# Two banks for the transposed probabilities of window attention, the text layers in the shared bank, and the values straight from rows staged twice

## What was changed

- `tp` has two banks. Both halves of a quarter's transposes are issued at the head of the slot, and the second waits for the copy of the same half of the quarter before, not for the copy of the first half.
- The bank `tx` is gone. The text layers' three products go through `gp`, and the read-outs of them move on ScalarE and VectorE to the heads of the slots. Part of a layer's end (`HALF`, `CAND`) moves from VectorE to GpSimd and to the row after; the ReLU of the hidden part is a new operation on ScalarE. The layer's sum moves from the first slot to the second.
- The V product, its copy `vf` and the transposes of `vf` are gone. GpSimd stages each window twice, side by side, and TensorE multiplies each pair of twins, as stationary operand, with `wv`, which gives the values with tokens on partitions at once. The bias of V is taken through the projection in the opening and added to the projection's bias (`bo_v`).
- ScalarE's order in a slot: reciprocals, both copies of transposes, the copies from `gp`, the exponential, then the K copy or the second read-out of V.
- Rows 0 and 1 stand ahead of the loop over rows on the engines that loop.

```diff
@@ -341,10 +341,14 @@
     return rows[:, :, c0:c0 + nw * width].rearrange("p i (w j) -> p w i j", w=nw)
-def window_view(t, part):
+def window_view(t, part, twin=None):
     _, n, i0, _, nw, w0, j0, width = part
-    v = t.rearrange("p (w i j) -> p w i j", w=NW, i=WS)
+    if twin is not None:
+        t = t.rearrange("p (w t m) -> p w t m", w=NW, t=2)[:, :, twin, :]
+        v = t.rearrange("p w (i j) -> p w i j", i=WS)
+    else:
+        v = t.rearrange("p (w i j) -> p w i j", w=NW, i=WS)
     return v[:, w0:w0 + nw, i0:i0 + n, j0:j0 + width]
...
             return core.sb(ctx, f"at{blk}_{name}", shape, dt)
-        xw = sb("xw", [P, 2, ROW])
+        xw = sb("xw", [P, 2, 2 * ROW])
         qf = sb("qf", [P, 2, ROW + C - WN])
         kf = sb("kf", [P, 2, ROW])
         km = sb("km", [P, 2, NW, NH * WN])
-        vf = sb("vf", [P, NW, 2 * WN])
         vb = sb("vb", [2 * WN, 2, NW, NH * 32])
         e = sb("e", [P, 4, 2, NH * WN])
         mx = sb("mx", [P, 2, 2 * NH])
@@ -384,9 +387,8 @@
         oc = sb("oc", [P, ROW])
         po = sb("po", [P, 2, ROW])
         scores = core.ps(ctx, f"at{blk}_scores", [P, 2, 2, 512])
-        tp = core.ps(ctx, f"at{blk}_tp", [P, 512])
+        tp = core.ps(ctx, f"at{blk}_tp", [P, 2, 512])
         op = core.ps(ctx, f"at{blk}_op", [P, 512])
-        tx = core.ps(ctx, f"at{blk}_tx", [P, 512])
         gp = core.ps(ctx, f"at{blk}_gp", [P, 512])
         def schedule(emit_prep, emit_slot, finish, eng, unrolled=False):
...
@@ -399,11 +401,12 @@
                     for q in range(4):
                         emit_slot(k, j, c, q)
             rows(0)
+            rows(1)
             if unrolled:
-                for k in range(1, NW - 2):
+                for k in range(2, NW - 2):
                     rows(k)
             else:
-                with eng.Fori(1, NW - 2) as k:
+                with eng.Fori(2, NW - 2) as k:
                     rows(k)
             rows(NW - 2)
             rows(NW - 1)
...
@@ -432,9 +441,10 @@
             @block.gpsimd
             def _(pool):
                 def stage(k, j, c):
-                    pool.wait_ge(v_mm, CREDIT + BC + c + 1 - 2)
+                    pool.wait_ge(vt_mm, CREDIT + 2 * (BC + c + 1 - 2))
                     for part in window_parts(shifted, j, k):
-                        last = pool.tensor_copy(window_view(xw[:, j, :], part), image_view(xn, j, part))
+                        for twin in range(2):
+                            last = pool.tensor_copy(window_view(xw[:, j, :], part, twin), image_view(xn, j, part))
                     last.then_inc(staged, 1)
                 def residual(k, j, c):
...
                 def text_steps(k, s):
                     base = layer_base(k)
+                    if s == 0 and layer_before(k) is not None:
+                        b = layer_before(k)
+                        pool.wait_ge(text.step, CREDIT + b + text.INVERT)
+                        pool.tensor_scalar(text.inv[:, 0:TT], text.inv[:, 0:TT], 0.5, None, ALU.min).then_inc(text.step, 1)
+                        pool.wait_ge(text.step, CREDIT + b + text.HALF)
+                        pool.tensor_tensor(text.sq[:, :], text.sq[:, :], text.inv[:, 0:TT], ALU.add).then_inc(text.step, 1)
+                        pool.wait_ge(text.step, CREDIT + b + text.CAND)
+                        pool.tensor_tensor(text.xc[:, :], text.sq[:, :], text.inv[:, TT:2 * TT],
+                                           ALU.mult).then_inc(text.step, 1)
                     if base is None and not last_norm(k):
                         return
                     b = TL * text.STEPS if base is None else base
-                    if s == 0:
+                    if s == 1:
                         pool.wait_ge(text.step, CREDIT + b)
                         pool.tensor_tensor(text.x[:, :], text.x[:, :], text.hs[:, :], ALU.add).then_inc(text.step, 1)
                     if s == 4:
@@ -472,8 +491,8 @@
                         pool.tensor_scalar(text.ex[:, :], text.ex[:, :], 1e38, 1.0, ALU.min, ALU.add).then_inc(text.step, 1)
                 def slot(k, j, c, q):
-                    if q == 0:
-                        text_steps(k, 4 * j)
+                    if q < 2:
+                        text_steps(k, 4 * j + q)
                     if q == 0 and not is_first(c):
                         mask_heads(j, c, 3)
                     elif q > 0 and not is_last(c):
...
@@ -501,28 +520,30 @@
             @block.tensor
             def _(pe):
+                def one_of_twins(j):
+                    return xw[:, j, :].rearrange("p (w t m) -> p w t m", w=NW, t=2)[:, :, 0, :]
+
                 def k_product(j, c):
                     pe.wait_ge(staged, CREDIT + BC + c + 1)
                     pe.wait_ge(vt_out, CREDIT + 2 * (BC + c))
-                    pe.matmul(gp[:, :ROW], p["wk"], xw[:, j, :], start=True, stop=True).then_inc(k_mm, 1)
+                    pe.matmul(gp[:, :ROW], p["wk"], one_of_twins(j), start=True, stop=True).then_inc(k_mm, 1)
                 def q_product(j, c):
                     pe.wait_ge(k_out, CREDIT + BC + c + 1)
-                    pe.matmul(gp[:, :ROW], p["wq"], xw[:, j, :], start=True, stop=True).then_inc(q_mm, 1)
-
-                def v_product(j, c):
-                    pe.wait_ge(q_out, CREDIT + BC + c + 1)
-                    pe.matmul(gp[:, :ROW], p["wv"], xw[:, j, :], start=True, stop=True).then_inc(v_mm, 1)
-
-                def v_transposes(c, half_row, before):
-                    pe.wait_ge(v_out, CREDIT + BC + c + 1)
+                    pe.matmul(gp[:, :ROW], p["wq"], one_of_twins(j), start=True, stop=True).then_inc(q_mm, 1)
+
+                def v_products(j, c, half_row, before):
                     if half_row:
                         pe.wait_ge(vt_out, CREDIT + 2 * (BC + c) + 1)
                     elif before is not None:
                         pe.wait_ge(proj_out, CREDIT + BC + before + 1)
+                    else:
+                        pe.wait_ge(q_out, CREDIT + BC + c + 1)
                     for w in range(4):
-                        m = pe.transpose(gp[0:2 * WN, w * P:(w + 1) * P], vf[:, 4 * half_row + w, :],
-                                         core.ident[:, :])
+                        win = 4 * half_row + w
+                        m = pe.matmul(gp[0:2 * WN, w * P:(w + 1) * P],
+                                      xw[:, j, win * 2 * WN:(win + 1) * 2 * WN], p["wv"],
+                                      start=True, stop=True)
                     m.then_inc(vt_mm, 1)
                 def score(j, c, q):
...
@@ -541,9 +562,9 @@
                 def transposes(c, q, w):
                     g = c * 4 + q
                     pe.wait_ge(exped, CREDIT + BQ + g + 1)
-                    pe.wait_ge(t_out, CREDIT + 2 * (BQ + g) + w)
+                    pe.wait_ge(t_out, CREDIT + 2 * (BQ + g - 1) + w + 1)
                     for hp in range(4):
-                        m = pe.transpose(tp[0:2 * WN, hp * P:(hp + 1) * P],
+                        m = pe.transpose(tp[0:2 * WN, w, hp * P:(hp + 1) * P],
                                          e[:, q, w, hp * 2 * WN:(hp + 1) * 2 * WN], core.ident[:, :])
                     m.then_inc(t_mm, 1)
...
@@ -574,10 +595,20 @@
                                           start=(half == 0), stop=(half == 1))
                     m.then_inc(pv_mm, 2)
-                def projection(c, v_row):
+                def text_read(k, j):
+                    base = layer_base(k)
+                    if base is not None:
+                        pe.wait_ge(text.step, CREDIT + base + (text.EXP if j else text.LOG))
+                    elif last_norm(k):
+                        if j:
+                            pe.wait_ge(text.final, CREDIT + 2)
+                        else:
+                            pe.wait_ge(text.step, CREDIT + TL * text.STEPS + text.LOG)
+
+                def projection(c, q_row):
                     pe.wait_ge(o_out, CREDIT + 2 * (BC + c + 1))
-                    if v_row is not None:
-                        pe.wait_ge(v_out, CREDIT + BC + v_row + 1)
+                    if q_row is not None:
+                        pe.wait_ge(q_out, CREDIT + BC + q_row + 1)
                     else:
                         pe.wait_ge(vt_out, CREDIT + 2 * (BC + NCH))
                     for half in range(2):
...
                                       start=True, stop=True)
                     m.then_inc(proj_mm, 1)
-                def text_steps(k, s):
+                def text_steps(k, s, c):
                     base = layer_base(k)
                     if base is None and not last_norm(k):
                         return
                     b = TL * text.STEPS if base is None else base
-                    if s == 0:
+                    if s == 1:
+                        pe.wait_ge(q_out, CREDIT + BC + c + 2)
                         pe.wait_ge(text.step, CREDIT + b + text.ADD)
```

(164 more changed lines are left out.)

## The computation

```python
# window attention, for each window of 49 tokens and 8 heads of 8 channels
qkv = (xw @ qkv_w.T + qkv_b)
attn = softmax(q * 8**-0.5 @ k.T + rpb[rpi] (+ amask where shifted))
o = (attn @ v) @ proj_w.T + proj_b
# one text layer
h = layernorm(x, g, b) @ W                 # hidden, gate
value = sigmoid(gate) * g(hidden)          # g(h) = h + 0.5 for h >= 0, else sigmoid(h)
x = x + scan(1 - sigmoid(gate), value)     # h_t = a_t * h_(t-1) + value_t
```

## Baseline

| | |
|---|---|
| median of 3 executions | 2145.73 us (2144.51 to 2149.45) |
| the profiled execution | 2146.66 us, its span 2144.9 us |
| busy share of the whole span | PE 80%, DVE 63%, ACT 65%, POOL 52% |
| granted clock of TensorE, mean | 0.864 of full speed |
| first and last score product start | 98.2 us and 819.4 us, 1024 matmul instructions |
| K product | 64 instructions, two for each of 32 rows (16 in each block) |

### Its profile

One profiled execution on the slowest core, in us unless ns is written; L12 is line 12 of the kernel. 1 busy time (PEld: TensorE's weight loads), 2 busy tenths in 40 slices (PEclk: granted clock), 3 DMA queues, 4 the chain that ended last, 5 costly groups with the idle time before them and its releaser, 6 DMA issues. The chain is left out here.

```text
span 2144.9 us, 41398 instructions
## 1 busy us (share of the span) xinstructions
PE 1726.1 (80%) x14076; PEld 676.3 (32%) x14076; DVE 1346.8 (63%) x1942; ACT 1398.7 (65%) x2725; POOL 1125.6 (52%) x1228
## 2 busy tenths in 40 slices
PE   7588888796888887986677777687776586799999
PEld 3155455321455453232222222122221122233333
DVE  3466666413666664149999999999999624311111
ACT  5567777665777776677766677667775476555554
POOL 3734444305444443038999999999999613100000
PEclk9899999997999999996767766666675699999999
DMA  2000000000000000025656556565565000000000
GB/s 72 3 3 7 5 7 2 2 1 3 2 7 5 7 2 2 1 53 134 135 117 138 124 125 140 111 139 130 116 142 117 19 1 1 1 12 12 12 12 16
DMA packets 58429, 103.80 MB, mean 48 GB/s; under 512 B 18496, under 2 KB 36992, under 8 KB 58112
## 3 DMA queue, kind: packets, MB, share of 16 engines
q1 hardware_dynamic: 58240, 101.32, 20.9%
HBM read 84.26 MB, written 17.03 MB: 47 GB/s over the span
## 5 line engine op out<-in xcount | busy, mean ns | idle before, releaser
L1391 POOL TENSOR_TENSOR mb_hc<-mb_hst,mb_crep 128x396 f32<-128x396 f32 x512 | 516.1, 1026 | 41.7 <-DVE mb_hst L1347 36.6
L1347 DVE TENSOR_TENSOR_SCAN mb_hst<-mb_da,mb_carry,mb_dr 128x396 f32<-128x396 f32 x448 | 513.0, 1146 | 0.0
L1211 ACT ACTIVATE mb_da<-mb_rep,a_t 128x396 f32<-128x396 f32 x512 | 305.0, 620 | 151.7 <-DVE mb_hst L1347 144.1
L1333 DVE TENSOR_TENSOR mb_dr<-mb_rep,mb_brep 128x396 f32<-128x396 f32 x512 | 335.1, 655 | 7.0 <-issue 6.8
L453 POOL TENSOR_TENSOR at_km<-at_kf,pack_base 128x784 f32<-128x784 f32 x128 | 192.6, 1514 | 135.1 <-ACT at_kf L670 134.2
L1161 PE MATMUL mb_ysum<-mb_hc,pack_mamba 128*32 128x396 f32 x1024 | 161.3, 714 | 104.6 <-POOL mb_hc L1391 104.3
L1577 ACT ACTIVATE me_hid<-me_ps,pack_moe 128x396 f32<-128x396 f32 x256 | 137.3, 588 | 141.1 <-PE me_ps L1525 141.1
L546 PE MATMUL at_tp<-pack_base,at_e 128*98 128x128 f32 x1024 | 158.3, 277 | 56.7 <-ACT at_pt L707 54.7
L707 ACT ACTIVATE at_pt<-at_tp 98x512 f32<-98x512 f32 x256 | 152.0, 594 | 61.3 <-PE at_tp L546 61.3
L1149 PE MATMUL mb_brep<-mb_bc,pack_mamba 32*128 32x396 f32 x256 | 158.3, 707 | 28.0 <-DVE mb_dr L1333 27.0
L818 DVE TENSOR_TENSOR at_scores<-at_scores,bias 128x784 f32<-128x784 f32 x128 | 125.0, 977 | 71.5 <-PE at_scores L537 70.7
(11 more groups left out here) (194 smaller groups left out, 3122.2 us busy)
## 6 DMA issues: line engine op xcount, KB each, us to landing
mb_rep<-dt_rows SPq DMA_DIRECT2D x128, 396.0 KB, 6.4
mb_crep<-c_rows SPq DMA_DIRECT2D x128, 198.0 KB, 8.4
dt_rows<-mb_dtu SPq DMA_DIRECT2D x32, 396.0 KB, 2.4
out_dram<-me_tok SPq DMA_DIRECT2D x32, 99.0 KB
tx_w<-txt_w_dram SPq DMA_DIRECT2D x12, 129.0 KB, 2.0
pack_swin<-swin_dram SPq DMA_DIRECT2D x2, 649.5 KB, 7.2
pack_mamba<-mamba_dram SPq DMA_DIRECT2D x1, 1040.5 KB, 9.9
pack_moe<-moe_dram SPq DMA_DIRECT2D x1, 977.0 KB, 4.6
```

The lines of the kernel that those rows point to most:

```text
L1211: act.activation(da[:, g % DAB, :], rep[:, k % 2, w % 4, 0, :], ACT.Exp, scale=p["A"][:, w:w + 1]).then_inc(decay, 1)
L1333: dve.tensor_tensor(dr[g % DRB][:, :CH], rep[:, k % 2, w % 4, 1, :], brep[g4 % 2][:, :CH], ALU.mult).then_inc(driven, 1)
L1347: dve.tensor_tensor_scan(hst[:, g % HSB, :], da[:, g % DAB, :], dr[g % DRB][:, :CH], before, ALU.mult, ALU.add).then_inc(scanned, 1)
L1391: pool.tensor_tensor(hc[:, g % HCB, :], hst[:, g % HSB, :], crep[:, k % 2, w // 4, :], ALU.mult).then_inc(hc_done, 1)
```

## Expected

No engine alone was taken to bound the attention rows; TensorE's idle 2.4 us a row was most of what could be won. Saving 1.3 us over 32 rows gives 42 us, less perhaps 1 us of opening: 2104 us, between 2080 and 2128.

## Timing with the edit

The kernel now needs 2.9% less time.

The changed kernel takes 2083.6 us (2081.67 to 2084.91), the kernel before 2147.39 us beside it (2144.51 to 2149.45): a ratio of 0.9712, 95% interval 0.9692 to 0.9731, or 64 us less.

A forecast was written before the change was run, and what follows sets the result against it.

The forecast's parts named there:

- The ping-pong through the one bank is the largest wait to win: Attention rows, before the transposes: TensorE's largest wait, ended by ScalarE's copy, 7.0 us in four rows, 1.75 a row.
- 1.3 us saved a row, somewhat over half of TensorE's idle 2.4: Attention rows: TensorE idles 3.06 and 1.73 us, 2.4 on average; a better order saves 1.3 us a row.
- the forecast 42 us: Whole kernel: the saving of 1.3 us a row over 32 attention rows.
- part of the wait return: Attention rows: transposes still need the exponential of two quarters before, value products the second copy; no size given.
- TensorE's work stays about the same: Attention rows: losing the V product saves 0.82 us; eight transposes becoming two-pass matmuls add about 0.9 us a row.
- the 0.45 us estimated: V groups on TensorE: eight passes instead of four add about 0.45 us for each half row.
- ScalarE loses 0.91 us a row: Attention rows: ScalarE no longer makes the V copy, 0.91 us a row; the added ReLU is small, in two rows.
- The shared bank puts some tenths of a microsecond back: Attention rows: text layers taking turns in the shared bank may cost up to some tenths of a microsecond a row.
- The rival: Shared bank: text products and twelve layers' chains stall TensorE about 2 us a row, giving 2160 us; slower by over 0.2%: 0.07.

## Afterwards

### Why the prediction was right in direction and low in size

**The main cause.** The kernel became 64 us faster because the transposed probabilities have two banks, and TensorE's two groups of transposes and ScalarE's two copies of them can each follow one another directly. With the change kept but one transpose bank, TensorE's second group behind the product for the bank that K, Q, V and the projection share, and ScalarE's work between its copies, the kernel took 2154.7 us instead of 2083.6, which is 71 us and 10 us slower than the kernel before; the rest of the change wins nothing with one bank. Of the 71 us, 28 us hang on the two groups being adjacent: with two banks and the groups apart it was 2111.6 us. The other 43 us are the bank's wait together with ScalarE's work between the two copies. That old order and an earlier K copy cost 14.5 us with two banks (2098.1 us), so the bank alone should be worth about 29 us or more, if the order costs no more with one bank than with two.

**"The ping-pong through the one bank is the largest wait to win."** Right. TensorE waited 28.1 us for ScalarE's copies before the transposes of the first attention block (16 rows of windows), and waits 0.0 us there now. The Trainium skill, page "PSUM — Partial Sum Buffer", section "Summary: rules for kernel authors", says to aim at a different bank when one is read while a matmul runs. On that page it guards against two engines meeting in one bank. Here semaphores keep them apart in every kernel, and the traces agree with the rule in another way, by what the one bank costs in waits: with one bank 22.6 us there, with two banks and the same order of TensorE 0.0 us.

**"1.3 us saved a row, somewhat over half of TensorE's idle 2.4."** This is the step that was mis-sized, so the forecast 42 us became 64. The 1.3 was a share chosen from the idle time and not added up from terms. A row gives 33.2 / 16 = 2.1 us. Idle time of TensorE over most of the first block fell from 56 to 25 us. I had let part of the wait return before the transposes and the value products; little did: in three rows after, TensorE stands still for 0.44 to 0.80 us. Two things had no term of their own. With the groups adjacent the products for the shared bank no longer come before it is read out: with two banks and the groups apart the first block was 13.1 us longer, 10.6 of it in such waits and 2.5 in busy time, and the whole kernel 28 us. That eight transposes in one run take 1.04 us from start to end, where two runs of four take 0.60 to 0.64 us each, is thus the smaller part. And ScalarE's new order with the later K copy brings 13 to 14.5 us. The V part, counted as no loss, went the other way. The time still fell inside the range, near its lower end; errors of both signs stood in it.

**"TensorE's work stays about the same" in the V part.** Right as work: 35.0 us became 37.5 us in the first block. The Trainium skill, page "TensorE: Matmul & The Clock Gate", section "Part 4: PE-mode transpose", gives about 275 ns for a transpose of 128x128 in one kernel; it states that for bf16, and this trace has 273 ns (median) for one of 128x98 in fp32. Eight passes instead of four lengthen a V group by 0.5 us, 1.12 us against 0.61 to 0.64, near the 0.45 us estimated.

**"ScalarE loses 0.91 us a row" as part of the gain.** Wrong as a gain. With the V part undone (a V product, its copy and transposes of the copy again) and all else kept the kernel took 2071.8 us, 12 us less than with it, though ScalarE had 13.5 us more work in the first block. The V part is a loss inside a gain. Put alone on the kernel before it gave 2168.2 us, 23 us more. With one bank the reason is the place of the work: the V product (0.82 us) filled TensorE's wait between the two transpose groups, whose starts lie 1.47 us apart with the product and without it. Leaving V products and copies out of 30 of the 32 rows gave 2148.3 us beside 2143.9: no gain at all. The lengthened V groups stand elsewhere, where they count: from the first of them to the second group of transposes it was 2.51 us and is 3.09 us in one row, and the block is 0.6 us a row longer. With two banks there is no such wait, so by these figures the V product costs its 0.8 us and the longer groups 1.0 us, an estimate of 0.2 us a row against the V part. The first block shows 3.3 / 16 = 0.21 us, of which 2.4 of the 3.3 us are TensorE's busy time. In the second block it is 5.0 us. Whether the six staging copies of a shifted row cause the difference wasn't tried; TensorE's wait for staged rows is only 0.8 us longer there with the V part (8.7 against 7.9 us).

**"The shared bank puts some tenths of a microsecond back."** The trace bears that out: 4.4 us of TensorE's waits before the projection for the text layers' read-out in the first block, 4.4 / 16 = 0.3 us a row. The rival, 2 us a row and 2160 us, did not come; its own figures, 64 us lost and 42 won, give about 2168 us and not 2160. What sharing costs in all wasn't measured by a run of its own.

**Left open.** Two banks alone, on the kernel before, were not run, nor was the change without its text part. The traced executions with and without the V part differ by 13.1 us, of which the attention makes 8.3 and the opening 0.9; the other 3.9 us lie behind the attention, in the same instructions (0.8 us between the last up-projection and the Mamba scan, 1.7 and 1.4 us in the stages after). Executions of one kernel spread as much (2069.6 to 2075.1 us with the V part undone), so this may be no effect of the change. Nor is it settled why one bank with the V part, the new text order and the later K copy (2154.7 us) is 13 us better than one bank with the V part alone (2168.2 us). The place of the K copy is a candidate: ScalarE stood still 5.1 us before its K copies in the first block of the one, and 26.2 us in the other.

### What to carry to other kernels

Before work is taken off an engine, look at what stands next to it in that engine's order: if it fills a wait for another engine, its removal only lengthens that wait, however many microseconds the page gives it. When a product ping-pongs with its read-out through one PSUM bank, a second bank pays twice, once for the wait and once because the groups can then run as one, which moves what stands behind them and its waits too. A change of several parts that wins as a whole can hold a part that loses; undoing each part alone finds it, and here the kernel without its V part was the fastest of all that were run.

### What the runs showed that was not expected

- The removal of 25 us of TensorE's and 27 us of ScalarE's work left the time 0.2% longer (ratio 1.0022, 1.0012 to 1.0032).
- VectorE's scans in the Mamba stage, whose code the change does not touch, have a median of 1148 ns before and 1019 ns after, and 1032 ns with the V part undone. The stage hardly moved: from its first scan to the first up-projection of the MLP behind it, it was 758.8 us and is 757.7 us. VectorE was busy 730.05 us of it and is busy 730.00 us; its instructions overlap in the trace, and a scan follows the one before every 1.41 us in both. The longer durations were no extra work.
- The order of the same instructions on ScalarE, copies of the transposes first and the K copy behind the exponential, is worth 13 to 14.5 us.
- Two adjacent groups of four transposes show 8.6 us less busy time in a block than the same groups apart (67.1 against 75.7 us), and TensorE as a whole only 2.5 us less.
